# Value projections in pairs of groups, reordered openings, and earlier splits of the MLP's first up weights in a two-layer transformer kernel on eight cores

**Profile.** One profiled execution on the slowest core, in us unless ns is written; L12 is line 12 of the kernel. 1 busy time (PEld: TensorE's weight loads), 2 busy tenths in 40 slices (PEclk: granted clock), 3 DMA queues, 4 the chain that ended last, 5 costly groups with the idle time before them and its releaser, 6 DMA issues. The chain is left out here.

```text
span 1082.6 us, 17224 instructions; the slowest of 8 cores (1072.5 to 1082.6 us)
## 1 busy us (share of the span) xinstructions
PE 1043.3 (96%) x5359; PEld 880.6 (81%) x5359; DVE 669.0 (62%) x1660; ACT 741.3 (68%) x1686; POOL 642.9 (59%) x514
## 2 busy tenths in 40 slices
PE   7989999999999999999999999999899998999987
PEld 4868888888888888888888888888677876888876
DVE  5666657767665775766677566656773345454467
ACT  5888858867776876787687688667483155655564
POOL 3677646756854774775577377546276246756543
PEclk9999999999999999999999999999987886888889
DMA  8222413312131331323222121120251235544463
GB/s 249 60 59 55 112 32 101 107 45 88 54 104 41 91 108 44 94 60 92 86 57 60 44 70 53 49 69 1 53 139 59 59 89 154 145 137 127 112 189 111
DMA packets 77921, 93.68 MB, mean 87 GB/s; under 512 B 5924, under 2 KB 42916, under 8 KB 77832
## 3 DMA queue, kind: packets, MB, share of 16 engines
q1 hardware_dynamic: 77686, 92.51, 29.8%
q10 hardware_dynamic: 146, 0.07, 0.0%
HBM read 92.04 MB, written 0.26 MB: 85 GB/s over the span
## 5 line engine op out<-in xcount | busy, mean ns | idle before, releaser
L556 POOL TENSOR_TENSOR a_rope<-a_rope,a_sin 128x512 f32<-128x512 f32 x70 | 90.8, 1298 | 233.9 <-ACT a_rope L614 233.9
L637 ACT ACTIVATE a_prob<-a_prob,a_neg 128x384 f32<-128x384 f32 (+3 forms) x256 | 141.1, 554 | 31.5 <-DVE a_neg L830 30.4
L830 DVE CUSTOM_DVE_ANT_0 a_prob<-wide_ps_wide,a_mask 128x384 f32<-128x384 f32 (+3 forms) x256 | 115.1, 483 | 27.6 <-PE wide_ps_wide L67 25.7
L857 DVE TENSOR_TENSOR a_pT_lo<-a_ps_t,a_pT_hi 128x384 fp32r<-128x384 f32 (+1 forms) x192 | 110.9, 591 | 19.1 <-ACT a_pT_hi L646 16.8
L65 PE MATMUL a_ps_x<-a_wo_lo,a_oT_hi 128*128 128x512 f32 (+1 forms) x260 | 107.0, 412 | 1.5 <-issue 1.0
L874 DVE SCALAR_TENSOR_TENSOR all_acc<-a_ps_x,a_inv,all_acc 128x512 f32<-128x512 f32 x116 | 86.6, 747 | 31.1 <-issue 29.1
L646 ACT ACTIVATE a_pT_hi<-a_ps_t 128x384 fp32r<-128x384 f32 (+1 forms) x192 | 92.5, 517 | 14.4 <-PE a_ps_t L1055 13.2
L67 PE MATMUL a_ps_x<-a_wo_hi,a_oT_hi 128*128 128x512 f32 (+1 forms) x260 | 101.3, 390 | 0.0
L66 PE MATMUL a_ps_x<-a_wo_hi,a_oT_lo 128*128 128x512 f32 (+1 forms) x260 | 100.7, 387 | 0.0
L544 POOL TENSOR_TENSOR a_wo_lo<-wide_ring,a_wo_hi 128x512 fp32r<-128x512 f32 x65 | 84.9, 1307 | 23.6 <-ACT a_wo_hi L603 23.6
L559 POOL TENSOR_TENSOR a_rope<-a_rope 128x512 f32<-128x512 f32 x70 | 91.8, 1312 | 10.4 <-POOL a_rope L556 0.4
(11 more groups left out here) (429 smaller groups left out, 3183.1 us busy)
## 6 DMA issues: line engine op xcount, KB each, us to landing
wide_ring<-in_L_attn_w_q SPq DMA_DIRECT2D x64, 256.0 KB, 3.3
wide_ring<-in_L_attn_w_o SPq DMA_DIRECT2D x64, 256.0 KB, 2.7
all_x<-in_L_wmod SPq DMA_DIRECT2D x10, 1024.0 KB, 5.7
wide_ring<-in_L_attn_w_lv SPq DMA_DIRECT2D x32, 256.0 KB, 2.8
wide_ring<-in_L_attn_w_lo SPq DMA_DIRECT2D x32, 256.0 KB, 2.6
wide_ring<-in_L_ffn_w SPq DMA_DIRECT2D x24, 256.0 KB, 3.3
wide_ring<-in_L_attn_w_v SPq DMA_DIRECT2D x16, 256.0 KB, 3.0
wide_ring<-in_L_attn_w_k SPq DMA_DIRECT2D x16, 256.0 KB, 3.3
```

Source lines behind the costliest of these rows:

```text
L556: pool.tensor_tensor(swapped[:, n % 2], swapped[:, n % 2], k["sin"][:], ALU.mult).then_inc(sin_done, 1)
L637: act.activation(row, row, ACT.Exp, bias=neg[:, u % 2, i:i + 1], scale=-1.0, accum_out=total[:, u % 4, i:i + 1]).then_inc(exp_done, 1)
L830: dve.tensor_tensor_reduce(prob[:, u % 2, SCORE_AT[i]:SCORE_AT[i] + (i + 1) * P], ps_s[:, bank, at:at + (i + 1) * P], k["mask"][:, S - (i ...
L857: dve.tensor_tensor(pT.lo[:, part], ps_t[:, (3 * u + pc) % 2, 0:part.stop - part.start], pT.hi[:, part].bitcast(F32), ALU.subtract).then_i ...
```

**Old kernel.**

| what | value |
|---|---|
| time, median of 3 runs | 1083.58 us (1082.88 to 1097.62) |
| the profiled execution: its time, its span | 1084.53 us, 1082.6 us (slowest of 8 cores, 1072.5 to 1082.6) |
| busy: TensorE, its weight loads | 1043.3 us (96%), 880.6 us (81%) |
| busy: VectorE, ScalarE, GpSimd | 669.0 us (62%), 741.3 us (68%), 642.9 us (59%) |
| 0 to 20 us: TensorE busy, DMA share | 12.40 us, 0.86 |
| 60 to 80 us (first steps): TensorE busy, granted clock | 16.31 us, 1.00 |
| 880 to 920 us (second attention opens): TensorE busy, clock | 35.29 us of 40, 0.73 |
| 920 to 1000 us (its middle): TensorE busy, clock | 80.00 us of 80, 0.81 |
| 1040 to 1083 us (end of it, and the MLP): TensorE busy | 33.23 us of 43, 0.95 to 0.96 |
| TensorE's waits for the MLP's up weights (low parts) | 0.9 us for GpSimd's, 0.7 us for VectorE's |

**Task.**

```python
x = L0_attn_hidden_states                                  # (2, 512, 512)
h = _layernorm(x) * (1 + ca) + sa                          # layer 0
x = x + ga * _L0_attn_ref(h, ...)                          # plain and latent attention, 32 heads each
h = _layernorm(x) * (1 + cb) + sb
x = x + gb * _L0_ffn_ref(h, ...)                           # 3 experts, top 2
h = _layernorm(x) * (1 + ca) + sa                          # layer 1
x = x + ga * _L1_attn_ref(h, ...)
h = _layernorm(x) * (1 + cb) + sb
x = x + gb * _L1_ffn_ref(h, ...)                           # silu(h @ Wg.T) * (h @ Wu.T) @ Wd.T, width 1376

def _L1_attn_ref(hidden_states, w_q, w_k, w_v, w_o):
    q = (hidden_states @ w_q).reshape(B, S, Hkv, g, D)     # Hkv 8, g 4, D 128
    k = (hidden_states @ w_k).reshape(B, S, Hkv, D)
    v = (hidden_states @ w_v).reshape(B, S, Hkv, D)
    scores = jnp.einsum('bqhgd,bkhd->bhgqk', q, k) * scale
    scores = jnp.where(causal, scores, -jnp.inf)
    probs = jax.nn.softmax(scores, axis=-1)
    attn = jnp.einsum('bhgqk,bkhd->bqhgd', probs, v)
    return attn.reshape(B, S, Hq * D) @ w_o
```

**Change tried.** In the second attention the values of two neighbouring groups are projected together: the activations are the stationary operand, and 256 columns of weights (two heads) move, so that the result has rows on the partitions and needs no turning. Each item `("v", g)` makes two of the four row tiles of a pair. The weights of a pair come in two pieces of 256 KB that hold two of the four chunks each, in one buffer instead of two; the `vT` items, their copies and their transposes are gone.

```diff
-    first_items = [("k", 0), ("vT", 0), ("q", 0)]
-    order = first_items + [("qT", 0), ("k", 1), ("v", 0), ("q", 1), ("vT", 1), ("qT", 1), ("v", 1)]
+    first_items = [("k", 0), ("q", 0), ("v", 0)]
+    order = first_items + [("qT", 0), ("k", 1), ("q", 1), ("v", 1), ("qT", 1), ("v", 2)]
     for g in range(2, GROUPS):
-        order += [("q", g), ("k", g), ("qT", g), ("vT", g), ("v", g)]
+        order += [("q", g), ("k", g), ("qT", g)] + [("v", g + 1)] * (g + 1 < GROUPS)
...
-        wk, wv = sc.split("wk", [P, 2, NC, HD]), sc.split("wv", [P, 2, NC, HD])
-        wq, wo = sc.split("wq", [P, NC, GH * HD]), sc.split("wo", [P, WS, D])
-        kT, v, qT = sc.split("kT", [P, 2, S]), sc.split("v", [P, 2, TB * HD]), sc.split("qT", [P, 2, TB * P])
+        wk, wv = sc.split("wk", [P, 2, NC, HD]), sc.split("wv", [P, NC, 2 * HD])
+        wq, wo = more, sc.split("wo", [P, WS, D])
+        kT, v, qT = sc.split("kT", [P, 2, S]), sc.split("v", [P, 2, TB, 2 * HD]), sc.split("qT", [P, 2, TB * P])
...
+                    if kind == "v":
+                        for t in range(2 * (g % 2), 2 * (g % 2) + 2):
+                            last = value_tile(g, t)
                         last.then_inc(proj_done, 1)
                         return
...
+                def value_tile(g, t, chunks=range(NC)):
+
+                    for c in chunks:
+                        if t % 2 == 0 and c % 2 == 0:
+                            pe.wait_ge(split_done, piece_n["v", g // 2 * 2 + c // 2, 0] + 1)
+                        last = mm3(pe, bank_of(("v", g))[:, t % 2 * 2 * HD:(t % 2 + 1) * 2 * HD], hT[:, c, t * P:(t + 1) * P], wv[:, c, :],
+                                   c == 0, c == NC - 1)
+                    return last
...
-                        last = mm3(pe, ps_o[:, j * P:S], v[:, g % 2, j * HD:(j + 1) * HD], pT[:, part], j == 0, j == TB - 1)
+                        values = v[:, g // 2 % 2, j, g % 2 * HD:(g % 2 + 1) * HD]
+                        last = mm3(pe, ps_o[:, j * P:S], values, pT[:, part], j == 0, j == TB - 1)
...
                         project(("qT", g + 1))
                         if g >= 1:
-                            project(("vT", g + 1))
+                            project(("v", g + 2))
                     scores(g + 1)
                     output(g)
-                    project(("v", g + 1))
+                    if g == 0:
+                        project(("v", 2))
```

```diff
+        def early_piece(n):
+
+            up, c = divmod(n, NC)
+            return (more if up else hT)[:, c], wide_weights["u" if up else "g", 0][:, c]
...
-                def early_high(c):
-
-                    act.wait_ge(proj_done, use["v", GROUPS - 1] - 1)
-                    act.wait_ge(w_in["g", 0], 16)
-                    act.activation(hT.hi[:, c], wide_weights["g", 0][:, c], ACT.Copy).then_inc(early_hi, 1)
+                def early_high(n):
+
+                    to, source = early_piece(n)
+                    act.wait_ge(proj_done, use["k", GROUPS - 1])
+                    act.wait_ge(w_in["u" if n >= NC else "g", 0], 16)
+                    act.activation(to[0], source, ACT.Copy).then_inc(early_hi, 1)
...
-                        for c in range(2, NC) if g else ():
-                            early_high(c)
+                        for n in range(2, 6) if g else ():
+                            early_high(n)
...
+                for n in range(6, 2 * NC):
+                    early_high(n)
                 next_norm.rows_scalar(act)
...
-    EARLY = NC
+    EARLY = 2 * NC
```

```diff
-            between = [first_pieces[2:4], first_pieces[4:5], first_pieces[5:6], []]
+            between = [first_pieces[1:2], first_pieces[2:4], first_pieces[4:6], []]
             split_high(first_pieces[0])
-            split_high(first_pieces[1])
...
                 exponentials(s, UNIT_ORDER if s < LAG else UNIT_ORDER[:2])
+                for pc in (1, 2) if s < LAG else ():
+                    pT_high(s - 1, pc)
...
-            for n in range(AHEAD):
-                modulation(n, 0)
-            for c in range(1, NC):
-                modulation(0, c)
-                norm.low(dve, c - 1)
-                modulation(1, c)
-            norm.low(dve, NC - 1)
+            for c in range(NC):
+                for n in range(AHEAD):
+                    modulation(n, c)
+                norm.low(dve, c)
...
+                for pc in (1, 2) if s < LAG else ():
+                    pT_low(s - 1, pc)
                 if s < U:
                     o_low(s - 2)
...
-                for c in range(NC):
+                early, late = first_items[:2], first_items[2:]
+                for items_now, c in ((early, 0), (early, 1), (late, 0), (late, 1), (first_items, 2), (first_items, 3)):
                     pe.wait_ge(norm.lo_done, c + 1)
-                    for item in first_items:
+                    for item in items_now:
...
-                between = {2: 1}.get(s, 0)
+                between = {2: 1, 3: 1}.get(s, 0)
```

More of the change, by code:

```diff
@@ L715, in _ @@
                     pT_high(s - 1, 0)
+                for item in turning[:1] if s == 3 else ():
+                    high(item)
                 exponentials(s, UNIT_ORDER if s < LAG else UNIT_ORDER[:2])
+                for pc in (1, 2) if s < LAG else ():
+                    pT_high(s - 1, pc)
                 if s >= U:
@@ L720, in _ @@
                     pT_high(s - 1, 0)
-                for item in turning[:1]:
+                for item in turning[:1] if s != 3 else ():
                     high(item)
@@ L729, in _ @@
                     high(item)
-                pT_high(s - 1, 1)
-                pT_high(s - 1, 2)
+                for pc in (1, 2) if s >= LAG else ():
+                    pT_high(s - 1, pc)
                 alone = [item[0] for item in items(s)] == ["lk"]
@@ L1495, in own_pieces @@
 def own_pieces():
-    pieces = [("k", 0, 0), ("v", 0, 0)] + [("q", 0, c) for c in range(NC)] + [("k", 1, 0)]
+    pieces = [("k", 0, 0), ("v", 0, 0), ("q", 0, 0), ("q", 0, 1), ("v", 1, 0), ("q", 0, 2), ("q", 0, 3), ("k", 1, 0)]
     for g in range(-1, GROUPS):
@@ L1502, in own_pieces, with values_after @@
             pieces += [("wo", g, h) for h in range(GH)]
-        if g + 2 < GROUPS:
-            pieces += [("v", g + 2, 0)]
-    return pieces
+        pieces += values_after(g)
+    return pieces
+def values_after(g):
+    first = g + 3 if g % 2 else g + 2
+    return [("v", first, 0), ("v", first + 1, 0)] if g == 0 or g > 0 and g % 2 and first < GROUPS else []
 def own_load(sp, a, ring, raw_in, n, piece):
@@ L1522, in own_attention @@
 def own_attention(nc, outer, a, ident, modT, gates, hT, acc, x, ps_wide, ring, raw_in, norm, next_norm, x_own, wide_weights, w_in,
-                  early_hi, early_lo):
+                  early_hi, early_lo, more):
     WS = 8
@@ L1571, in target @@
             kind, g = item
-            return {"k": kT, "v": v, "qT": qT}[kind][:, g % 2, :]
+            if kind == "v":
+                pair, half = divmod(g, 2)
+                return [t.rearrange("p t n -> p (t n)") for t in v[:, pair % 2, 2 * half:2 * half + 2, :]]
+            return {"k": kT, "qT": qT}[kind][:, g % 2, :]
         def weight_target(piece):
             kind, g, c = piece
-            if kind in ("k", "v"):
-                return [t.rearrange("p c n -> p (c n)") for t in (wk if kind == "k" else wv)[:, g % 2, :, :]]
+            if kind == "k":
+                return [t.rearrange("p c n -> p (c n)") for t in wk[:, g % 2, :, :]]
+            if kind == "v":
+                return [t.rearrange("p c n -> p (c n)") for t in wv[:, 2 * (g % 2):2 * (g % 2) + 2, :]]
             return wq[:, c, :] if kind == "q" else wo[:, (g * GH + c) % WS, :]
@@ L1625, in _ @@
                     split_low(piece)
[L1626 to L1629, removed]
+                for n in range(2 * NC):
+                    to, source = early_piece(n)
+                    pool.wait_ge(early_hi, n + 1)
+                    pool.tensor_tensor(to[1], source, to[0].bitcast(F32), ALU.subtract).then_inc(early_lo, 1)
             @block.scalar
@@ L1635, in split_high @@
                     n = piece_n[piece]
[L1636 to L1637 removed]
+                    if kind == "k" and g >= 2:
+                        act.wait_ge(proj_done, use["k", g - 2])
+                    elif kind == "v" and g >= 2:
+                        act.wait_ge(proj_done, use["v", g // 2 * 2 - 1])
                     elif kind == "q" and g >= 1:
@@ L1698, in _ @@
                 own_high(3)
-                for piece in pieces[NC:RAW + 1]:
+                for piece in pieces[NC:RAW + 2]:
                     split_high(piece)
@@ L1733, in _ @@
                             high(("qT", g + 1))
-                    if g >= 0:
-                        split_existing(("v", g + 2, 0))
+                        if g + 2 < GROUPS:
+                            high(("v", g + 2))
+                    for piece in values_after(g):
+                        split_high(piece)
```

(22 more changed lines are left out.)

65 lines of the change are left out of this document (35 added, 30 removed).

**After the run.** About level: a run takes 0.41% more time than it did.

| what | before | after |
|---|---|---|
| median of 20 executions each | 1083.79 us | 1089.36 us |
| ratio after to before, 95% interval | | 1.0041 (1.0023 to 1.0058) |
| the profiled execution: its time, its span | 1084.53 us, 1082.6 us | 1091.14 us, 1089.1 us |

The account below looks back on a forecast made before the run. The prediction took TensorE, busy 96% of the span, as the bound. Savings of 3.8 + 1.5 + 2 = 7.3 us were to bring 1083.6 to about 1076.3 us, between 1069 and 1083.

Parts of the forecast that it names:

- first attention: At the first attention's start, the new order of steps 0 to 3 and of the modulation was to save 1.5 us.
- value projection without turning: In the second attention, projecting two groups' values as rows, without transposes, was to save 3.8 us.
- MLP's early splits: Four splits of the first up weights, moved to the attention's idle end, were to save 2 us in the MLP.
- two waits of TensorE: At the first attention's start: 2.5 us for transposed probabilities' low halves, 2.4 us for first normalised low halves; 1.5 us taken.
- the feared slower loading of weights: Value projection: at 0.18 us instead of 0.13, 192 matmuls add 9.6 us, about 1086 us in all; slower had chance 0.02.
- The rows that were read: TensorE's second-attention timeline: transposes and the matmul behind take 0.80 us, the next matmul 0.26, so turning costs 0.54 a group.
- multiplying by eight: Second attention: eight groups at 0.54 us give 4.3 us, taken as 3.8 because the first group or so may be hidden.

**Why the change made the kernel slower, and where the prediction went wrong.**

**The main cause is VectorE's new order in the opening.** A chunk of the first normalised activations passes VectorE (modulation), ScalarE (scale, and the high half) and VectorE again (the low half). Before, VectorE did the first modulation of the next chunk while ScalarE worked; the change does both modulations of a chunk and then its own low half, so VectorE stands still for 1.51 us four times in a row. The last low half starts at 29.3 us instead of 26.0 (means of eight cores), and the first scores of the first attention at 42.3 instead of 39.2 us, 3.1 us later. With that order alone put back they start at 39.9 us, and the experts 2.4 us earlier: VectorE's waits fall from 6.0 to 3.3 us and its eight modulations from 9.8 to 9.0. In the kernel before the waits were 5.1 us (1.8 of them for loads) and the modulations 7.3, as GpSimd's splits held them up less: one takes 0.69 us alone and up to 1.80 beside a split. So against the kernel before, longer modulations are the larger part of the delay (2.4 us, with 0.9 of waiting); how much of that the other orders of the opening bring was not separated.

**The loss is carried to the end.** From there TensorE is almost always busy, so a late start is never made up: the experts start 4.7 us later, 3.1 from the opening and 1.6 from the new order of the first steps, at the same granted clock of 1.00. The first attention's part put alone into the kernel before made its span 5.5 us longer on cores at full clock (a mean granted clock of 0.985 or more), and the experts in it start 5.5 us later too. The whole change measured a ratio of 1.0041, 4.4 us.

Step by step, what was forecast and what was measured:

| step | forecast | measured |
|---|---|---|
| first attention | 1.5 us faster | 4.7 us slower to the experts' start; 5.5 slower alone |
| value projection without turning | 3.8 us faster | 0.41 to 0.45 us faster per middle group, but the whole stage 0.3 us slower at the clock of the first two profiled executions (0.88 to 0.89), 2.9 at full clock |
| MLP's early splits | 2 us faster | 0.1 us slower |
| the whole | 7.3 us faster | 4.4 us slower |

**The first attention: the step that turned the sign.** The forecast read two waits of TensorE, 2.5 us for low halves of transposed probabilities and 2.4 us for normalised low halves, and took it that an order which names those pieces differently attacks them. It did not ask what VectorE itself waits for in front of each low half: ScalarE, 1.51 us, which the next chunk's modulation was hiding in part; nor what its modulations cost beside GpSimd's splits. TensorE's wait for the normalised low halves rose from 2.4 to 3.9 us on the slowest cores (2.0 to 4.6 in the mean of eight). The other wait did fall, from 2.5 to 1.0 us, but waits of 1.0 us (ScalarE's scaled probabilities) and 0.9 us (the output's low half) came in its place, and these steps as a whole got longer: with them put back alone the experts start at 784.8 us instead of 786.3. TensorE's waits in the 80 us behind the first scores account for 0.7 us of that (4.9 us against 4.2 before); the rest stands in no wait and stays open.

**The value projection: the size per group held, the stage did not.** The pace was forecast rightly: matmuls of 256 columns start 0.13 us apart over a row of 24, so the feared slower loading of weights did not happen. The middle groups went from 19.29 to 18.88 us at a clock of 0.81, 0.41 us where 0.54 was forecast. The rows that were read showed the queries' transposes, which stay; the values' took the same 0.81 us with the matmul behind them, but that matmul takes 0.33 us without them, not the 0.26 of a steady row, as it follows shorter ones, and the 24 matmuls take 3.31 us where the 12 took 3.25: 0.81 - 0.33 - 0.06 = 0.42 us. The step that failed is multiplying by eight. The new order makes values one group earlier, and in the two end groups it is not the projection that counts. At full clock group 0 grew by 4.2 us (19.6 against 15.4): it makes a set more, 24 matmuls, and on cores with a clock of 1.00 in this group TensorE waits there 2.2 us, new with the pairs, for GpSimd's low halves of the next pair's weights. The end took from the last groups the work that had filled waits: the time from group 6's transposes to the last group's scores fell by 1.1 us only, with a new wait of 1.5 us for the queries' low half, and the time from those scores to the last transposes rose by 1.5. The pairs alone, with everything else as before, measured a span of 1059.1 us against 1056.4 at full clock.

**A part of that is a collision of two engines.** VectorE scales the last group's probabilities while GpSimd splits weights in a row. The scaling of 384 columns took 1.0 to 5.1 us with the pairs (mean 2.6), 2.0 in the mean with the old values, and 0.42 us on every core when four of the splits had been moved away: the collision was there before, and with the pairs it costs some 0.6 us more. The page "SBUF — State Buffer" of the Trainium skill, section "🔬 SBUF: two separate sides", says that GpSimd and VectorE, in its 2-port modes or with two inputs in SBUF, share a pair of ports under an exclusive lock, that whichever starts first holds it for its whole instruction, and that the other is fully blocked meanwhile. The trace agrees that VectorE stands still, and shows one thing beside it: on the slowest of these scalings it stayed blocked over four of GpSimd's splits of 1.26 us one after another, and on another core it got through while the row went on. Removing the collision alone paid nothing, since the moved splits, and those behind them on GpSimd, came late: from the last output to the MLP it took 16.1 to 17.9 us instead of 11.8.

**The MLP: the wait went, the stage stayed.** TensorE's 0.9 us of waiting for GpSimd's low halves of the up weights is gone, as forecast, but the stage took 29.4 us against 29.3, and on cores at full clock 29.3 without and 29.6 with the early splits. TensorE's clock did not set it either: it was 0.80 to 0.85 in the MLP after and 0.94 to 1.00 before, on the cores compared. The chain of waits of the kernel after (core 1: start, us, what) shows what holds the end:

```profile
1055.37 17.11 DMA mlp_wd<-in_L_ffn_W_down
...
1073.33 1.67 ACT wide_hT_hi L2138 x3
```

and that of the kernel before (core 6) the same:

```profile
1048.06 17.58 DMA mlp_wd<-in_L_ffn_W_down
...
1066.73 1.67 ACT wide_hT_hi L2091 x3
```

The down weights' transfer starts when the MLP does and takes 17 us here (14 to 18 on the eight cores of either kernel, in whose chains it stands on all), and ScalarE's splits and the last matmuls come behind it. Time saved ahead of it is waited for there: ScalarE waits for this transfer on five of eight cores in either kernel, 0.9 to 1.1 us before and 1.3 to 3.3 after. On the other three it does not wait, and the stage takes 29.0 us there in both; what holds it on these was not separated. The forecast took TensorE's waits in the MLP as a gain and did not follow the chain of waits that set the end.

**The clock.** The time is that of the slowest core, and the clock decides which that is. In the profiled execution of the kernel before, cores 4 to 7 were granted 0.81 until 1045 us, cores 0 to 3 until 952 or 953; after, cores 0 and 1 until 1048, the others until 956 to 958. Like beside like, the spans grew from 1080.7 to 1087.1 us (6.4) and from 1074.0 to 1078.7 (4.7). Of the 17 executions after that took under 1100 us, 11 had such a late pair (a mean clock of 0.942 to 0.948) and took 1088.2 to 1091.3 us, six had none and took 1081.8 to 1084.6. How often the kernel before had one is not on record, so part of the measured 4.4 us may be clock, either way. The 4.7 us ahead of the experts, where the clock is 1.00 in both, and the runs compared at full clock are not.

At full clock, the two parts measured one by one lose 5.5 and 2.4 us, more than the whole did, as the second attention lost 2.9 us there and 0.3 in the first two executions. Some 2 us of that difference arise up to the end of group 0, which grew by 4.1 us at full clock (38.6 to 42.7) and by 2.0 there (43.7 to 45.7): the wait of 2.2 us for GpSimd's low halves is at most 0.15 us on the cores whose clock in this group was 0.83 or less. There the slower TensorE hides the late GpSimd.

**What to carry to other kernels.**

Before counting a wait as attacked by a new order, follow the one who is waited for: what does that engine wait for just ahead of the piece, and which work of its own fills that wait now? A gain read in the steady middle of a stage is multiplied by the middle groups alone; work that is moved a group earlier lengthens the first group and leaves the last one without filler, so both ends are to be counted on their own. And an idle-time gain ahead of a transfer that ends the stage (14 to 18 us of down weights here) is not a gain.

**What the runs showed of the hardware that was not expected.**

- A VectorE scaling in SBUF of 128x384 took up to 5.1 us while GpSimd split weights one after another (1.26 us each), against 0.42 us with GpSimd idle; a product of two SBUF operands of 128x512 took up to 1.80 us beside one split, against 0.69.
- Matmuls of 256 columns, each with a new stationary operand, keep 0.13 us between starts at a granted clock of 0.81 over a row of 24; the first one behind a transpose takes 0.1 us more, and a first one of 512 columns behind some of 128 columns takes 0.33 us instead of 0.26.
- Cores of one execution that do the same work are granted different clocks, in pairs (0.944 beside 0.959 in the profile after), and their ends lie 3 to 13 us apart (17 executions of the kernel after).
- With the pairs and the old first attention (core 0), around TensorE's wait of 5.8 us for the last probabilities (1000.0 to 1005.8 us), the granted clock fell to 0.50, from 1003.6 to 1010.5 us, and matmuls of 512 columns then started 0.43 us apart, against 0.23 behind it.
